# Flamingo cross attention and MoE on one core: maxima and exponentials by head pairs, and a new order table

**Trace summary.** The page is one execution under the profiler, slowest core; times in us unless marked ns, Lnnn a source line. Parts: engine busy times, 40 slices in busy tenths (PEclk is TensorE's granted clock), DMA queues, the critical chain, the costliest instruction groups (busy, mean ns, idle before and its releaser), DMA issues. The chain is left out here.

```text
span 4474.7 us, 87781 instructions
## 1 busy us (share of the span) xinstructions
PE 4082.6 (91%) x30693; PEld 1736.8 (39%) x30693; DVE 3527.4 (79%) x7733; ACT 2661.6 (59%) x5523; POOL 1646.9 (37%) x2168
## 2 busy tenths in 40 slices
PE   5999999999999999999999999999999993988881
PEld 2333333333333333333333333333333322777771
DVE  6888888898989898989898989898989753444442
ACT  1666666666666676767576666666666570545440
POOL 1122323232323242423232323232323222788883
PEclk7999999999999999999999999999999996999996
DMA  4233434343434343434343434343434345888988
GB/s 132 69 93 86 123 87 121 88 120 85 122 84 123 86 119 90 114 95 114 95 114 95 111 87 118 88 121 87 120 87 120 101 119 179 151 150 150 150 149 253
DMA packets 353211, 514.12 MB, mean 115 GB/s; under 512 B 84628, under 2 KB 190724, under 8 KB 352832
## 3 DMA queue, kind: packets, MB, share of 16 engines
q1 hardware_dynamic: 258192, 378.10, 31.6%
q0 software_dynamic: 87728, 115.39, 14.2%
q10 hardware_dynamic: 6912, 15.67, 1.1%
HBM read 288.49 MB, written 201.27 MB: 109 GB/s over the span
## 5 line engine op out<-in xcount | busy, mean ns | idle before, releaser
L808 ACT ACTIVATE prob<-ring 128x512 f32<-128x512 f32 (+3 forms) x4352 | 2119.9, 565 | 966.6 <-PE ring L593 956.5
L1011 DVE TENSOR_REDUCE pmx<-ring 128x1 f32<-128x512 f32 (+1 forms) x3328 | 1982.2, 659 | 143.6 <-PE ring L675 129.3
L593 PE MATMUL ring<-stacks 64*128 64x512 bf16 (+1 forms) x8704 | 1247.0, 365 | 52.8 <-issue 32.2
L617 PE MATMUL outs<-prob,vt 128*32 128x512 f32 x8704 | 1083.5, 570 | 14.3 <-POOL prob L1215 13.5
L593 PEld LDWEIGHTS ring<-stacks 64*128 64x128 bf16 (+1 forms) x8704 | 323.3, 95 | 1108.3 <-issue 549.8
L675 PE MATMUL ring<-stacks 64*128 64x512 bf16 x3072 | 623.7, 385 | 16.1 <-DVE pmx L1011 7.1
L1285 POOL TENSOR_TENSOR split<-rest,split 128x512 bf16<-128x512 f32 (+1 forms) x224 | 218.4, 975 | 916.0 <-DVE split L1105 913.8
L1731 POOL DMA_INDIRECT scratch_sums<-e_yo,e_tok x320 | 495.9, 1550 | 116.8 <-issue 89.0
L1011 DVE TENSOR_REDUCE mc<-ring 128x1 f32<-128x128 f32 (+3 forms) x1024 | 428.5, 480 | 53.5 <-PE ring L700 52.7
L1703 DVE TENSOR_SCALAR e_yo<-e_py,e_wcol 128x256 f32<-128x256 f32 x320 | 140.1, 479 | 286.2 <-DMA scratch_sums<-e_yo,e_tok 286.2
L1215 POOL TENSOR_SCALAR_AFFINE_SELECT prob<-prob 128x512 f32<-128x512 f32 x256 | 166.4, 650 | 470.5 <-ACT prob L808 468.7
(11 more groups left out here) (168 smaller groups left out, 3688.3 us busy)
## 6 DMA issues: line engine op xcount, KB each, us to landing
stacks<-scratch_parts SPq DMA_DIRECT2D x1512, 64.0 KB, 3.4
stacks<-scratch_parts SPq DMA_DIRECT2D x756, 68.1 KB, 2.7
scratch_parts<-split SPq DMA_DIRECT2D x64, 768.0 KB, 3.8
e_xin<-scratch_slots SPq DMA_DIRECT2D x160, 289.0 KB, 3.5
scratch_parts<-split SPq DMA_DIRECT2D x32, 816.8 KB, 4.4
num<-oc POOLq DMA_DIRECT2D x256, 64.0 KB
den<-scratch_inverses POOLq DMA_DIRECT2D x63, 256.0 KB, 6.5
ct<-in_ctx_t_dram SPq DMA_DIRECT2D x16, 800.5 KB, 4.5
```

What stands on the lines that cost most here:

```text
L593: mm = eng.matmul(dst[0:m, q0:T], kst[g][step][on, pair, k0:k0 + m], qst[g][step][on, pair, qc + q0:qc + T], start=step == 0, stop=step == 1)
L617: mm = eng.matmul(po[32 * j:32 * j + 32, q0:T], vt[ch][0:m, VW * vi + VE * hl:VW * vi + VE * hl + 32], prob[0:m, n % 2, j, q0:T], start=kt ...
L808: eng.activation(prob[0:m, n % 2, j, q0:T], pm[0:m, PLANS[part.kind].bank[i], q0:T], ACT.Exp, scale=SCALE).then_inc(exped.sem, 1)
L1011: eng.tensor_reduce(dst, src, AX.X, ALU.max).then_inc(free_of(part, it, side), 1)
```

**Timings so far.**

- median of 3 runs: 4501.08 us
- profiled execution, span: 4474.7 us
- PE busy: 4082.6 us (91%)
- VectorE (DVE) busy: 3527.4 us (79%)
- ScalarE (ACT) busy: 2661.6 us (59%)
- GpSimd (POOL) busy: 1646.9 us (37%)
- PE weight load (PEld) busy: 1736.8 us (39%)

**Reference program.**

```python
# x (16, 512, 256), ctx (16, 1601, 128), 16 heads of 16, f32
def xattn(x, ctx):                       # x is layer-normalised
    q, k, v = heads(x @ Wq + bq), heads(x @ Wk + bk), heads(x @ Wv + bv)
    att = where(causal, q @ k.T / 4, -inf)
    y = softmax(att) @ v                 # 512 queries on 512 keys, causal
    qc, kc, vc = heads(x @ Wcq + bcq), heads(ctx @ Wck + bck), heads(ctx @ Wcv + bcv)
    y = y + softmax(qc @ kc.T / 4) @ vc  # 512 queries on 1601 keys
    return y.reshape(16, 512, 256) @ Wp + bp
x = x + tanh(g_xattn) * xattn(layernorm(x), ctx)
x = x + tanh(g_ffn) * ffn(layernorm(x))  # 32 experts (top 4, capacity) and a shared swiglu
```

**Patch.** Both heads of a pair now take two neighbouring banks, with one count on their semaphores: one exponential reads both (1024 elements a partition), and so does one reduction of the maxima. A claim takes the banks that were used longest ago instead of the next in turn. The causal maxima come in three blocks (the four diagonal tiles, the three others of the last queries, the three others between) instead of four rows of growing width, and the mask is added to all four diagonal tiles at once. The partial maxima lie in one array `tops`, which one reduction folds. The values' biases are no longer added to the values: their sum times `Wp` is added once to the output's bias. The values are evicted by ScalarE, one copy for up to four tiles, instead of VectorE with one addition a tile. The order tables are new.

```diff
+OWN = ("diagonal", "last", "middle")
+
+
 def max_items(g):
 
-    out = [("own", g, pair, qt) for pair in range(2) for qt in range(NQ)]
-    costs = [0.7 + 0.3 * qt for pair in range(2) for qt in range(NQ)]
+    out = [("own", g, pair, blocks) for pair in range(2) for blocks in OWN]
+    costs = [1.4, 1.1, 1.1] * 2
...
 PLACED = {
...
-    "value1": (1, 3, 6, 9, 12),
-    "stack2": (6, 10, 14),
-    "stack3": (44, 48, 52),
-    "finish_a": (8, 11, 22, 22, 23, 23, 31, 34, 34, 37),
+    "value1": (1, 3, 6, 7, 12),
+    "stack2": (4, 12, 18),
...
 MAXIMA = (
...
-    0, 0, 2, 1, 0, 1, 1, 2, 2, 0, 0, 1, 2, 2, 1, 1, 0, 1, 1, 1, 1, 1, 0, 2, 0, 1, 1, 2, 1, 1, 0, 0, 0, 2,
+    2, 0, 1, 0, 1, 0, 1, 2, 1, 0, 1, 1, 1, 1, 1, 1, 1, 0, 2, 0, 2, 0, 0, 2, 0, 0, 3, 1, 1, 1, 0, 0, 0, 2,
...
+PAIRED = ("own", "cross", "rest")
 BANKS = {"trans": 1, "split": 1, "value": 1, "own": 2, "cross": 2, "rest": 2, "shift": 1, "outproj": 1, "router": 1,
-         "hidden": 2, "shared": 1, "rank": 1, "spread": 2, "table": 1}
+         "hidden": 2, "shared": 1, "rank": 1, "spread": 2, "table": 1, "biases": 1}
...
+        self.age = [a - max(aged) - 1 for a in aged]
+
+        def claim(whats):
             nonlocal n
-            k = n % RB
-            self.bank[what], self.turn[what], self.before[what] = k, self.uses[k], self.last[k]
+            size = len(whats)
+            lo = min(range(RB - size + 1), key=lambda k: (max(self.age[k:k + size]), sum(self.age[k:k + size])))
+            for i, what in enumerate(whats):
+                self.bank[what], self.before[what] = lo + i, self.last[lo + i]
+                self.age[lo + i] = n
             n += 1
-            return k
+            return range(lo, lo + size)
+
+        def tell(what, k, by):
+            self.uses[by] += 1
+            self.told[what], self.last[k] = (by, self.uses[by]), ("ring", by, self.uses[by])
 
         for h, here in enumerate(self.items):
             if kind in "FML":
-                for i in (2 * h, 2 * h + 1):
-                    self.last[claim(i)] = i
+                for k in claim([(h, 0), (h, 1)]):
+                    self.last[k] = ("score", h)
             for it in here:
+                if it[0] in PAIRED:
+                    lo, hi = claim([(it, 0), (it, 1)])
+                    entries += 1
+                    self.number[it, 0] = entries
+                    tell((it, 0), lo, lo)
+                    self.last[hi] = self.last[lo]
+                    continue
                 for i in range(BANKS.get(it[0], 0)):
-                    k = claim((it, i))
+                    k, = claim([(it, i)])
                     entries += 1
-                    self.uses[k] += 1
-                    self.turn[it, i], self.number[it, i], self.last[k] = self.uses[k], entries, "ring"
+                    self.number[it, i] = entries
+                    tell((it, i), k, k)
...
-        pmx = sb("pmx", [128, 4, NQ, 4])
+        tops = sb("tops", [128, 4, 2, NQ, 4])
...
-                        i = 4 * n + 2 * pair + side
-                        dst = claim(part, i, PLANS[part.kind].turn[i])
+                        dst = take(part, 2 * n + pair, side) if step == 0 else pm[:, bank_of(part, 2 * n + pair, side), :]
                         pe.wait_ge(rowed[g], part, row_no(g))
                         on = slice(64 * side, 64 * side + (SR + 2 if step else PR))
                         mm = eng.matmul(dst[0:m, q0:T], kst[g][step][on, pair, k0:k0 + m],
                                         qst[g][step][on, pair, qc + q0:qc + T], start=step == 0, stop=step == 1)
-                        if step:
+                        if step and side:
...
                 elif what == "own":
-                    g, pair, qt = it[1:4]
-                    n = 128 * (qt + 1)
+                    g, pair, blocks = it[1:4]
                     pe.wait_ge(stacked[g], part, load_no(part, it))
                     dsts = [take(part, it, side) for side in range(2)]
-                    for side in range(2):
-                        on = slice(64 * side, 64 * side + PR)
-                        eng.matmul(dsts[side][:, 0:n], qst[g][0][on, pair, T + 128 * qt:T + n], kst[g][0][on, pair, 0:n],
-                                   start=True, stop=False)
-                    for half in range(2):
+                    runs_of = {"diagonal": [(qt, qt, 1) for qt in range(NQ)], "last": [(3, 0, 3)], "middle": [(1, 0, 1), (2, 0, 2)]}[blocks]
+                    at = 0
+                    for qt, k0, nk in runs_of:
                         for side in range(2):
-                            on = slice(64 * side, 64 * side + 64)
-                            mm = eng.matmul(dsts[side][:, n - 128 + 64 * half:n], identb[on, 64 - 64 * half:192 - 64 * half], maskb[on, 0:128 - 64 * half],
-                                            start=False, stop=half == 1)
-                            if half:
-                                mm.then_inc(ring.sem, 1)
+                            on = slice(64 * side, 64 * side + PR)
+                            mm = eng.matmul(dsts[side][:, 128 * at:128 * (at + nk)], qst[g][0][on, pair, T + 128 * qt:T + 128 * qt + 128],
+                                            kst[g][0][on, pair, 128 * k0:128 * (k0 + nk)], start=blocks != "diagonal" or at == 0,
+                                            stop=blocks != "diagonal")
+                        at += nk
+                    if blocks == "diagonal":
+                        for half in range(2):
+                            for side in range(2):
+                                on = slice(64 * side, 64 * side + 64)
+                                mm = eng.matmul(dsts[side].rearrange("p (q c) -> p q c", q=NQ)[:, :, 64 * half:128],
+                                                identb[on, 64 - 64 * half:192 - 64 * half],
+                                                maskb[on, 0:128 - 64 * half].unsqueeze(1).broadcast_to([64, NQ, 128 - 64 * half]),
+                                                start=False, stop=half == 1)
+                    mm.then_inc(ring.sem, 1)
...
+                elif what == "biases":
+                    dst = take(part, it)
+                    pe.wait_ge(late_in, part, LATE)
+                    pe.wait_ge(summed_bias, part, 1)
+                    for ch in range(2):
+                        mm = eng.matmul(dst[:, 0:C], bvs[:, ch:ch + 1].broadcast_to([128, 128]), wp[:, ch, :], start=ch == 0, stop=ch == 1)
+                        if ch == 1:
+                            mm.then_inc(ring.sem, 1)
...
-                for p in range(2):
-                    i, j = 4 * n + 2 * pair + p, 2 * pair + p
-                    act.wait_ge(scored, part, i + 1)
-                    act.wait_ge(summed, part, n - 1)
-                    eng.activation(prob[0:m, n % 2, j, q0:T], pm[0:m, PLANS[part.kind].bank[i], q0:T], ACT.Exp, scale=SCALE).then_inc(exped.sem, 1)
+                act.wait_ge(scored, part, 2 * n + pair + 1)
+                act.wait_ge(summed, part, n - 1)
+                eng.activation(prob[0:m, n % 2, 2 * pair:2 * pair + 2, q0:T], both_of(part, 2 * n + pair)[0:m, :, q0:T], ACT.Exp,
+                               scale=SCALE).then_inc(exped.sem, 1)
...
+                elif what == "value":
+                    ch, k0, nk = it[1:]
+                    full(act, part, it)
+                    act.wait_ge(summed, part, 0 if ch or part.kind == "P" else SLOTS // 2)
+                    n = REST if k0 + nk == NCT and nk == 1 else 128
+                    eng.copy(vt[ch][0:n, VW * k0:VW * (k0 + nk)].rearrange("p (k h e) -> p k h e", h=8, e=VE)[:, :, :, 0:D],
+                             pm[0:n, bank_of(part, it), 0:128 * nk].rearrange("p (k h d) -> p k h d", h=8, d=D)
+                             ).then_inc(free_of(part, it), 1)
...
-                elif what in ("cross", "rest", "own"):
-                    g, pair = it[1:3]
-                    for side in range(2):
-                        full(dve, part, it, side)
-                        src, at = pm[:, bank_of(part, it, side), :], 2 * side + pair
-                        if what == "cross":
-                            dst = pmx[:, at, it[3], it[4]:it[4] + 1]
-                        elif what == "rest":
-                            dst, src = pmx[:, at, :, 3], src[:, 0:66 * NQ].rearrange("p (q n) -> p q n", q=NQ)
-                        else:
-                            dst, src = mc[g % 2][:, 8 * at + 4 + it[3]:8 * at + 5 + it[3]], src[:, 0:128 * (it[3] + 1)]
-                        eng.tensor_reduce(dst, src, AX.X, ALU.max).then_inc(free_of(part, it, side), 1)
+                elif what in PAIRED:
+                    pair, src = it[2], both_of(part, it)
+                    full(dve, part, it)
+                    dve.wait_ge(whole, part, PLANS[part.kind].wholes[it])
+                    if what == "cross":
+                        dst = tops[:, pair:pair + 3:2, 0, it[3], it[4]:it[4] + 1]
```

(135 more changed lines are left out.)

34 lines of the change are left out of this document (17 added, 17 removed), and 6 rows, old and new, of the table MAXIMA.

**Estimate beforehand.** TensorE was taken to set the attention stage's pace, partly standing still for VectorE's and ScalarE's readers. 50 us of TensorE work plus 150 us of standstill made 200 us saved: 4300 us expected, range 4150 to 4470 us.

**After the run.** Run time went up by 1.8%.

The changed kernel takes 4584.1 us (median of 4 runs, 4581.29 to 4594.48) against 4503.2 us before: a ratio of 1.0184, with a 95% interval of 1.0165 to 1.0204. It is 81 us slower. The forecast was 4300 us and faster.

The account below looks back on a forecast made before the run.

Parts of the forecast that it names:

- the strongest way to the other side: Attention stage: pairs hold both banks longer, costing TensorE 0.1 us more per half slot (2176): about 4600 us; slower 0.11.
- the mask's 50 us: Attention stage, TensorE: the mask takes 33 us in 1000, half counted as saved, some 50 us.
- Cheaper readers shorten TensorE's standstill: Attention stage: less VectorE and ScalarE work removes two fifths of TensorE's standstill, 150 us.
- real standstill: Attention stage: half of TensorE's bank waits of about 200 us in 1000, some 370 us over 3500 us.
- What merging two readers saves: Attention stage: fixed parts dropped by pairs, about 115 ns a reduction (190 us of VectorE), 95 ns an exponential (near 200 us).
- The values: Attention stage: evicting the values leaves VectorE (about 85 us) and adds about 85 us to ScalarE.

Follow-up runs that it names:

- the pairing undone: Changed kernel with one exponential and one reduction per head, each freeing its own bank, banks in the fixed turn of before: 4520.22 us, ratio 1.0044.

**Why the prediction was wrong.**

**The main cause: joint release of two PSUM banks.** In the kernel before, each head of a pair had its own reader, and its bank came free at that reader's end. With both heads read by one instruction, both banks come free at its end. One experiment has one reader per head and claims the seven banks in the fixed turn of before. With the same instructions in the same order on the same banks, freeing both with the second head's instruction instead of one with each took the kernel from 4520 to 4658 us, 138 us. Merging the two instructions into one then gave back 81 us (4577 us). The difference, 57 us, is most of the measured loss of 81 us. With one reader and one release per head and the fixed turn of the banks, and all else as changed, the kernel took 4520 us against 4584. A merged reader also needs two neighbouring banks, and these alone take the early bank away as well: with one release per head, neighbouring banks cost 88 us (4608 against 4520), and with joint release nothing clear (4584 against 4577). So either of the two is enough to lose the early bank, and both have to go to get the 64 us back.

**What followed from it.** Two banks that are used together are also claimed together. With the neighbouring banks of the changed kernel, splitting the readers and freeing each bank early made it slower still (4608 us). There, by the kernel's own order of claims, 163 of 261 pairs take both banks of one earlier pair; in the fixed turn it is 72 of 260. Seven banks in a fixed turn put pairs at odd places: a pair's second bank is the one that held the first head of the pair three claims back when only pairs lie between, and that one is free half an instruction sooner. The prediction named this way (the first bank free 0.4 us later, only three pairs in seven banks, about 4600 us) but gave it as the strongest way to the other side, with 0.11 for slower. That was the step that failed: it was taken for a risk, and it was the rule. The time that it named, 4600 us, is near the measured 4584, but that is luck: its own price, 0.1 us in each of 2176 half slots, is 218 us and gives about 4720 us, or 4670 with the mask's 50 us. The measured loss is 0.04 us a half slot.

The Trainium skill, in "Perfetto Trace Analysis", section "Optimizing Scalar/DVE Operations", says: "If Scalar/Vector aren't saturated, but are causing bubbles on other engines, breaking up instructions may allow work to be completed sooner." The runs agree where the banks are claimed in the fixed turn: VectorE was busy 89% and ScalarE 66% from 1500 to 1740 us before, and breaking up the paired readers, each part freeing its own bank, took the kernel from 4577 to 4520 us. With neighbouring banks the same step cost 24 us (4584 to 4608), so it pays only where an early bank is of use to the next claim.

**Cheaper readers shorten TensorE's standstill: the step that failed in the sum.** Two fifths of an estimated 370 us of standstill, 150 us, were to go because VectorE and ScalarE get less work. They got it (VectorE 225 us less, ScalarE 40 us less), and the waits grew: the idle time of TensorE's weight load ahead of the scores and cross scores went from 1484 to 1661 us in the span (1547 with the pairing undone). VectorE's idle time ahead of the reductions went from 197 to 545 us, of which 410 stand there with the pairing undone too. TensorE waited for the end of a particular instruction, and not for an engine with too much to do: with the same work on both engines, the later release alone made that idle time 1692 us instead of 1547. The share of 370 us that was taken as real standstill was an assumption; no run shows it by itself.

**What merging two readers saves was sized at about double.** The prediction took it for the fixed part of a straight line through rows of 128 to 512 elements, about 115 ns for a reduction and 95 for an exponential. Measured over the whole kernel, by splitting the readers of the same work, a merge saves (2394.6 - 2280.3)/2048 = 56 ns for a reduction and (2120.2 - 2000.2)/2176 = 55 ns for an exponential. So the maxima became 130 us cheaper (2410.7 to 2280.3) and not 265. The values were undersized on VectorE, where they had taken 121 us (92.5 + 28.1) and not 85, and sized well on ScalarE (83.2 us, 85 expected). In sum VectorE saved 225 us and not 350, ScalarE 40 and not some 115.

**The mask on TensorE: right in kind.** The mask's matmuls fell from 128.3 to 64.6 us busy and the causal scores from 153.3 to 129.2. This stood in the sum with 50 us; how much of it reached the time by itself no run shows. With the pairing undone and the tables of before, the rest of the change made the kernel 0.46% faster than before (4485 against 4503 us).

**The tables: not weighed at all.** They depend on the readers. With paired banks the tables of before cost 65 us more than the new ones (4649 against 4584); with single readers in the fixed turn the new ones cost 35 us more than those of before (4520 against 4485). The 35 us went along with a granted clock of 0.958 to 0.963 as a mean over the run with the new tables, against 0.968 to 0.970 with those of before; the clock's share of them is open. The 65 us aren't the clock's: there the slower runs had the higher clock (0.967 to 0.970 against 0.959 to 0.961). The sum from before to after, in steps as run: causal blocks, biases, values and one signal for a pair's scores, 4503 to 4485; new tables, 4520; joint release, 4658; merged instructions, 4577; neighbouring banks, 4584. The order of the steps matters to their sizes: with the neighbouring banks ahead of the joint release, they are 4520 to 4608, and merged and released together 4584. Whether the values on ScalarE or the tables are to be named for the 20 us that remained with the pairing undone can't be split further: either one, put back alone, took them away (4505 and 4485 us). That TensorE signals a pair's scores once and not per head stayed in all runs, and is not tested.

**What to carry to other kernels.**

Where one engine fills buffers in turn and others empty them, ask what a merged reader does to the moment at which each buffer comes free, before counting its saved fixed cost: here a later release cost 138 us and the saved fixed cost gave back 81. Here short readers that free each bank on its own were the faster ones, but only in a fixed turn of seven banks, which put the pairs out of step; no run tried another number of banks. An order table that goes with one set of readers is to be tried again whenever the readers change; the same pair of tables differed by 35 us one way and 65 us the other.

**What the runs showed of the hardware.**

Two reductions of 512 elements from PSUM run back to back in hardly more than one of 1024 takes: over the kernel the merged one saved 56 ns on VectorE, and a merged exponential 55 ns on ScalarE. In order of time, two single reductions (pairing undone), and one merged (the changed kernel):

```profile
2002.92 1.29 DVE L1080 TENSOR_REDUCE tops<-ring 128x1 f32<-128x512 f32 x2
```

```profile
1999.52 1.22 DVE L1073 TENSOR_REDUCE tops<-ring 128x2 f32<-128x1024 f32 x1
```

A straight line through short and long instructions of different groups gave twice that. A mean length in a group's row (679 ns for a reduction of 512 elements) isn't its price where instructions follow one another: the busy time divided by the count was 618 ns, since each overlaps the next.

The Trainium skill, in "Perfetto Trace Analysis", section "Optimizing Scalar/DVE Operations", gives a per-instruction overhead of about 125 ns for VectorE on PSUM and about 51 ns for ScalarE on PSUM. For ScalarE the saving of a merge agrees (55 ns). For VectorE it is 56 ns, less than half of the page's figure, and the measurement decides.
